# A one-hot of row ends on VectorE: one comparison per 128-edge block with a scalar per partition, in place of two wide broadcast comparisons per tile

## The chip, the cores and the metric

The kernel runs on one core of a Trainium2 chip. The metric is the device time of one execution in microseconds (us), lower is better. Engines are named as in the profile: PE (TensorE matmul), PEld (its weight load), DVE (VectorE), ACT (ScalarE), POOL (GpSimd), SP (SyncE, which here only issues DMAs).

## What is computed

A graph of 4096 nodes with 128 features each and a dense 4096 x 4096 adjacency matrix of 0 and 1 (int32, 64 MiB), with few ones in a row. Two layers stand one behind the other, each on a normalised input and with a residual:

```
h = relu(layernorm(x));  x = x + max over neighbours j of h[j]
h = relu(layernorm(x));  e = h @ W.T
s = leaky_relu(e @ a1 + (e @ a2).T), masked by the adjacency
x = x + relu(softmax(s) @ e)
```

## The kernel before, in words

The 4096 rows are 32 tiles of 128 rows; two tiles make a pair, and a pair is one step of the first stage (16 pairs). SP streams the adjacency in halves of a tile (1024 KB each). The first stage turns each pair of tiles into lists of edges and takes the maximum over neighbours:

- ACT squares each half (`square`, L432), PE packs the bits of the mask into keys (`codes`, L1033), DVE reads the keys (`read_keys`, L655 to L724) into up to 16 neighbours per row, with a count per row.
- DVE makes for each tile a list of at most 640 edges, in 5 blocks of 128 (`spans`, L734 to L747; `lists`, L753 to L793). PE helps with matmuls in `list_ps` (L1115 and L1116). The list of node numbers goes to `idx` (L792), and POOL gathers the rows of `h` by it, nine indirect DMAs per pair (L402).
- Two steps later PE turns the gathered rows (`turn_gathered`, L1043), DVE scans along the edges with a running maximum that is reset at each row's start (`scan_max`, L607), PE turns the scan back (L1049), ACT saves it (`save_scan`, L461), and PE picks from each row's last edge (`pick_ends`, L1059) by a matmul with the one-hot matrix S.
- S is what the change is about. `last_row` holds for each tile and block, in partition p, the number of the row that ends at edge p of that block (1 to 128, 0 if none does). S[p, block, r] is 1 where r + 1 equals it. `row1` is the constant 1, 2, ..., 128 along the free dimension, the same in every partition.

DVE makes S in `row_ends(i, q, u, part)`: part 0 is blocks 0 to 2, part 1 blocks 3 and 4; u is the tile of the pair. `lists(i)` calls it four times for the pair before, i - 1, each time between two instructions of its own chain that wait for one another: (u 0, part 0) ahead of `kpos` (L763), which waits for PE's list matmuls; (u 0, part 1) between `kpos` and `onehot` (L770); (u 1, part 0) between `onehot` and `pick` (L776); (u 1, part 1) ahead of `idx` (L792). DVE runs its instructions in the order of the program. The steps 0 to 5 and 14 onward are written out; steps 6 to 13 are a hardware loop of four turns with two steps each, in which addresses that hang on the step are worked out in registers (FUSED_REGOPS in the trace).

The second stage (after about 305 us) gathers rows of the second layer and does the attention; it doesn't use S.

Of the kernel before, what the change touches and what calls it, by code (L numbers as in the profile page):

```python
# [6 lines left out]
ALU = mybir.AluOpType  # L7
# [3 lines left out]
P = 128  # L11
# [82 lines left out]
def build(nc, x, adj, W, a, consts, out, h_rows, e_rows):  # L94
# [15 lines left out]
    with ctx:  # L110
        def sb(name, shape, dt=F32):
            return ctx.enter_context(nc.sbuf_tensor(name, shape, dt))
# [4 lines left out]
        def sem(name):  # L117
            return ctx.enter_context(nc.semaphore(name))
# [4 lines left out]
        row1 = cst[:, C_ROW1:C_ROW1 + P]  # L123
# [29 lines left out]
        last_row = sb("last_row", [P, T, BLOCKS])  # L153
# [25 lines left out]
        S = sb("S", [P, 2, 2, BLOCKS, P])  # L179
# [66 lines left out]
        ends_made, seg_made, seg_taken = sem("ends_made"), sem("seg_made"), sem("seg_taken")  # L246
# [80 lines left out]
        def tile(buf, t, cols=slice(None)):  # L327

            return buf[:, bass.ds(t, 1), cols].rearrange("p a d -> p (a d)")
# [219 lines left out]
        def _(dve):  # L549
# [59 lines left out]
            def row_ends(i, q, u, part):  # L609

                lo, hi = ((0, 3), (3, BLOCKS))[part]
                last = last_row[:, bass.ds(i * 2 + u, 1), lo:hi].rearrange("p a b -> p b a").broadcast_to([P, hi - lo, P])
                dve.wait_ge(lists_taken, i + 1)
                dve.tensor_tensor(S[:, q, u, lo:hi, :], row1.rearrange("p (a r) -> p a r", a=1).broadcast_to([P, hi - lo, P]),
                                  last, ALU.is_equal).then_inc(ends_made, 1)

            def inverse_std(i):
                dve.wait_ge(std1_made, i + 1)
# [134 lines left out]
            def lists(i, q):  # L753
# [3 lines left out]
                if fill:  # L757
                    row_ends(i - 1, 1 - q, 0, 0)
# [7 lines left out]
                if fill:  # L766
                    row_ends(i - 1, 1 - q, 0, 1)
# [4 lines left out]
                if fill:  # L772
                    row_ends(i - 1, 1 - q, 1, 0)
# [449 lines left out]
```

## Time and profile before

| | us |
|---|---|
| time, median of 3 runs | 511.23 |
| lowest and highest | 509.13, 514.13 |
| span of the profiled execution, first to last instruction | 509.5 |
| DVE busy in it | 390.0 (77%) |
| PE busy | 329.1 (65%) |
| ACT busy | 281.7 (55%) |
| POOL busy | 281.5 (55%) |

The span is that of one execution and lies 1.7 us below the median. Busy shares are over the whole span, in which two stages with different limits follow each other, so what sets the time of the first stage has to be read from that stage alone. A DVE instruction's duration in the trace overlaps the start of the next one; what an instruction costs in a queue that is always full is its pitch, from its start to the start of the next.

### The profile page before, as it was taken

The numbers are of one execution on the slowest core, as the hardware profiler recorded it, in microseconds if no ns is written. First come the engines' busy times: TensorE is split into PE (matmuls) and PEld (weight loads), VectorE is DVE, ScalarE is ACT, GpSimd is POOL, SyncE is SP. The second block draws the span as 40 slices with busy tenths as digits, with TensorE's granted clock in tenths as the row PEclk, the third lists the DMA queues.
The fourth block names the chain that finished last, engine by engine and source line by source line (L and its number), as shares of the span: only waits on it lengthen the run. The fifth ranks groups of instructions, "written<-read, shape, count | busy, mean of one in ns | idle before, by whom it ended". The sixth has DMA issues, their size and how long they took to land. (4 is left out here: it accounts for less than half of the span.)

```text
span 509.5 us, 9762 instructions
## 1 busy us (share of the span) xinstructions
PE 329.1 (65%) x2567; PEld 273.0 (54%) x2567; DVE 390.0 (77%) x1765; ACT 281.7 (55%) x439; POOL 281.5 (55%) x292
## 2 busy tenths in 40 slices
PE   0235468778887778887767654656666656657564
PEld 0224346566666656666655643646555545657453
DVE  5774658999999999999997752576866766777764
ACT  2946687788879777879423230443333533334432
POOL 0004352666655555665566506777777777777760
PEclk9976589999999999989997885598988999897999
DMA  9999989999989999896221211222222222222220
GB/s 278 385 371 404 360 307 380 352 325 339 348 309 324 319 360 319 317 325 223 48 52 43 62 31 45 50 65 64 63 62 62 57 66 63 61 64 61 59 64 16
DMA packets 36316, 95.56 MB, mean 188 GB/s; under 512 B 6848, under 2 KB 23360, under 8 KB 28096
## 3 DMA queue, kind: packets, MB, share of 16 engines
q1 hardware_dynamic: 27072, 76.27, 41.3%
q0 software_dynamic: 9216, 18.97, 15.2%
q8 instruction: 11, 0.18, 0.1%
q14 instruction: 17, 0.14, 0.1%
HBM read 88.89 MB, written 6.32 MB: 187 GB/s over the span
## 5 line engine op out<-in xcount | busy, mean ns | idle before, releaser
L402 POOL DMA_INDIRECT G<-h_rows,idx x144 | 140.1, 973 | 148.7 <-DVE idx L792 97.7
L402 POOL DMA_INDIRECT G<-e_rows,idx x144 | 141.1, 980 | 63.4 <-issue 40.3
L432 ACT ACTIVATE mask<-adj_in,minus_off 128x2048 bf16<-128x2048 int32 x64 | 127.7, 1997 | 12.2 <-DMA adj_in<-in_adj_dram 12.2
L519 ACT ACTIVATE adj_in<-gt_ps 128x640 f32<-128x640 f32 x32 | 22.6, 705 | 109.8 <-PE gt_ps L1147 101.0
L1033 PE MATMUL front_ps<-mask,code_w 128*128 128x256 bf16 x512 | 69.9, 297 | 0.0
L1033 PEld LDWEIGHTS front_ps<-mask,code_w 128*128 128x128 bf16 x512 | 54.5, 106 | 10.0
L607 DVE TENSOR_TENSOR_SCAN scan<-cut,gt_ps 128x640 f32<-128x640 bf16 x32 | 47.4, 1480 | 6.3 <-PE gt_ps L1043 5.8
L461 ACT ACTIVATE scanT<-back_ps 128x640 f32<-128x640 f32 x32 | 22.4, 698 | 53.7 <-PE back_ps L1049 53.7
L1139 PE MATMUL back_ps<-cst,G 128*128 128x128 f32 x160 | 32.5, 328 | 26.2 <-DMA G<-e_rows,idx 25.9
L1155 PE MATMUL seg_ps<-G,adj_in 128*128 128x128 f32 x320 | 46.7, 299 | 1.6 <-ACT adj_in L519 1.6
L1059 PE MATMUL seg_ps<-scanT,S 128*128 128x128 f32 x320 | 44.9, 289 | 1.6 <-ACT scanT L461 1.6
L1139 PE MATMUL front_ps<-cst,G 128*128 128x128 f32 x160 | 29.7, 310 | 24.8 <-DMA G<-e_rows,idx 24.6
L1155 PEld LDWEIGHTS seg_ps<-G,adj_in 128*128 128x128 f32 x320 | 43.5, 213 | 2.1 <-ACT adj_in L519 2.1
L1147 PE MATMUL gt_ps<-cst,adj_in 128*128 128x128 f32 x160 | 27.7, 310 | 23.3 <-DVE adj_in L887 23.3
L1139 PEld LDWEIGHTS back_ps<-cst,G 128*128 128x128 f32 x160 | 24.9, 218 | 32.3 <-DMA G<-e_rows,idx 32.0
L1059 PEld LDWEIGHTS seg_ps<-scanT,S 128*128 128x128 f32 x320 | 39.6, 197 | 2.5 <-ACT scanT L461 2.1
L1139 PEld LDWEIGHTS front_ps<-cst,G 128*128 128x128 f32 x160 | 23.1, 203 | 30.0 <-DMA G<-e_rows,idx 29.4
L1147 PEld LDWEIGHTS gt_ps<-cst,adj_in 128*128 128x128 f32 x160 | 19.4, 156 | 29.4 <-DVE adj_in L887 18.5
L882 DVE CUSTOM_DVE_ANT_0 adj_in<-off,back_ps 128x640 f32<-128x640 bf16 x16 | 13.2, 822 | 27.5 <-PE back_ps L1139 16.3
L882 DVE CUSTOM_DVE_ANT_0 adj_in<-off,front_ps 128x640 f32<-128x640 bf16 x16 | 13.1, 821 | 26.2 <-DVEq L72 26.2
L467 ACT ACTIVATE cut<-back_ps 128x640 bf16<-128x640 f32 x32 | 22.5, 704 | 18.7 <-PE back_ps L1066 18.6
L1049 PE MATMUL back_ps<-cst,scan 128*128 128x128 f32 x160 | 25.2, 291 | 9.8 <-DVE scan L607 9.8
(143 smaller groups left out, 739.7 us busy)
## 6 DMA issues: line engine op xcount, KB each, us to landing
adj_in<-in_adj_dram SPq DMA_DIRECT2D x64, 1024.0 KB, 8.2
G<-h_rows,idx POOLq DMA_INDIRECT x144, 5.9
G<-e_rows,idx POOLq DMA_INDIRECT x144, 2.5
e_rows<-EN SPq DMA_DIRECT2D x16, 130.0 KB, 3.9
X<-in_x_dram SPq DMA_DIRECT2D x4, 512.0 KB, 6.9
h_rows<-H SPq DMA_DIRECT2D x4, 512.0 KB, 9.3
out_dram<-O SPq DMA_DIRECT2D x32, 64.0 KB
cst<-in_constants_dram SPq DMA_DIRECT2D x1, 651.0 KB, 4.9
```

The lines of the kernel that those rows point to most:

```text
L402: pool.indirect_dma_start(out=G[:, q, b, 0:width], out_offset=None, in_=table, in_offset=bass.IndirectOffsetOnAxis(ap=idx[q][:, k:k + 1], ...
L432: act.activation(mask[:, q, u, h * HALF:(h + 1) * HALF], adj_in[:, u, h * HALF:(h + 1) * HALF], ACT.Square, bias=minus_off[:, :], accum_ou ...
L467: act.activation(cut[:, q, u, :], back_ps[:, 0:EDGES], ACT.Copy).then_inc(cut_saved, 1)
L519: act.activation(probT[:, 1 - u, :, :].rearrange("p b d -> p (b d)"), gt_ps[:, 0:EDGES], ACT.Copy).then_inc(probT_saved, 1)
L607: dve.tensor_tensor_scan(scan[:, :], cut[:, q, u, :], gt_ps[:, 0:EDGES], 0.0, ALU.add, ALU.max).then_inc(scanned, 1)
L882: k = link.did(dve.tensor_tensor_reduce(z[:, u, :], off[:, :], tb_ps[u][:, 0:EDGES], 1.0, -3e38, ALU.add, ALU.max, zmax[:, :]))
L1033: ins = pe.matmul(keys, code_w[:, k, :], mask[:, q, u, k * GROUPS:(k + 1) * GROUPS], start=False, stop=(k == BITS - 1))
L1049: ins = pe.transpose(back_ps[:, b * P:(b + 1) * P], scan[:, b * P:(b + 1) * P], ident)
L1059: ins = pe.matmul(seg_ps[:, u * D:(u + 1) * D], S[:, q, u, b, :], scanT[:, u, b, :], start=(b == 0), stop=(b == BLOCKS - 1))
L1139: ins = pe.matmul(tb_ps[u][:, b * P:(b + 1) * P], G[:, q, u * SHARE + b, D:D + 1].broadcast_to([P, P]), ident, start=True, stop=True)
L1147: ins = pe.transpose(gt_ps[:, b * P:(b + 1) * P], prob[:, u, b * P:(b + 1) * P], ident)
L1155: ins = pe.matmul(seg_ps[:, 0:D], probT[:, u, b, :], G[:, q, u * SHARE + b, 0:D], start=(b == 0), stop=(b == BLOCKS - 1))
```

## The change

Each wide comparison (three blocks or two blocks at once, with `row1` and `last_row` both broadcast to the full shape, `tensor_tensor`) becomes one `tensor_scalar` per block: `row1` is the only tensor, and the value to compare with is a scalar per partition, one column of `last_row`. Per tile two instructions become five. The semaphore `ends_made` is still raised once per call, by the last of them; the wait ahead is the same, and so is the place of every call.

```
             def row_ends(i, q, u, part):
 
                 lo, hi = ((0, 3), (3, BLOCKS))[part]
-                last = last_row[:, bass.ds(i * 2 + u, 1), lo:hi].rearrange("p a b -> p b a").broadcast_to([P, hi - lo, P])
                 dve.wait_ge(lists_taken, i + 1)
-                dve.tensor_tensor(S[:, q, u, lo:hi, :], row1.rearrange("p (a r) -> p a r", a=1).broadcast_to([P, hi - lo, P]),
-                                  last, ALU.is_equal).then_inc(ends_made, 1)
+                for b in range(lo, hi):
+                    ins = dve.tensor_scalar(S[:, q, u, b, :], row1, tile(last_row, i * 2 + u, slice(b, b + 1)), None, ALU.is_equal)
+                ins.then_inc(ends_made, 1)
```

## Rows read from the trace of the kernel before

**Rows 1.** The head of the page.
```profile
span 509.5 us, 9762 instructions
```

**Rows 2.** Busy time by stretch: length, each engine's busy us (instructions), clock, DMA share, GB/s.
```profile
120.00:160.00 40.00, 29.96 (x287) 24.52 (x287) 38.10 (x173) 31.97 (x49) 23.13 (x24) 1.00 0.96 340
...
300.00:350.00 50.00, 27.15 (x142) 22.28 (x142) 26.53 (x114) 17.08 (x32) 32.42 (x33) 0.73 0.23 54
```

**Rows 3.** Who waited for whom, 80 to 235 us: us in total, times, longest.
```profile
POOL G L402 <- DVE idx L792: 37.4, 10, 4.3
...
ACT scanT L461 <- PE back_ps L1049: 24.2, 12, 2.4
...
DVE kpos L763 <- PE list_ps L1116: 3.2, 11, 0.4
...
SPq L345 <- ACT mask L432: 110.9, 41, 4.7
```

**Rows 4.** Groups of DVE instructions by line and shape: busy us, mean ns, idle before.
```profile
L614 DVE TENSOR_TENSOR S<-cst,last_row 128x384 f32<-128x384 f32 x32 | 17.7, 552 | 0.0
...
L614 DVE TENSOR_TENSOR S<-cst,last_row 128x256 f32<-128x256 f32 x32 | 13.5, 422 | 0.2 <-issue 0.2
...
L918 DVE TENSOR_SCALAR num<-num,dn 128x128 f32<-128x128 f32 x32 | 9.1, 285 | 0.1
...
L569 DVE TENSOR_SCALAR H<-X,rstd,nmr 128x128 f32<-128x128 f32 x16 | 4.3, 343 | 0.0
...
L589 DVE TENSOR_SCALAR code_w<-cst 128x128 bf16<-128x128 f32 x16 | 2.3, 223 | 0.2 <-DVE nmr L562 0.2
```

**Rows 5.** DVE in order of time, one step in the loop: start us, us, instruction.
```profile
153.96 0.55 DVE L614 TENSOR_TENSOR S<-cst,last_row 128x384 f32<-128x384 f32 x1
154.78 0.17 DVE L763 TENSOR_TENSOR kpos<-cst,list_ps 128x10 f32<-128x10 f32 x1 [0.27 <-PE list_ps L1116]
154.93 0.43 DVE L614 TENSOR_TENSOR S<-cst,last_row 128x256 f32<-128x256 f32 x1
155.27 0.32 DVE L770 TENSOR_TENSOR onehot<-cst,kpos 128x160 f32<-128x160 f32 x1
155.50 0.55 DVE L614 TENSOR_TENSOR S<-cst,last_row 128x384 f32<-128x384 f32 x1
155.97 0.31 DVE L776 TENSOR_TENSOR pick<-onehot,list_ps 128x160 f32<-128x160 f32 x1
```

**Rows 6.** DVE in order of time, at other places: runs of TENSOR_SCALAR (merged, xcount).
```profile
19.82 1.57 DVE L589 TENSOR_SCALAR code_w<-cst 128x128 bf16<-128x128 f32 x11
...
25.66 2.13 DVE L569 TENSOR_SCALAR H<-X,rstd,nmr 128x128 f32<-128x128 f32 x8
...
152.47 0.68 DVE L742 TENSOR_SCALAR ge_s<-iota_e,start 128x640 f16<-128x640 f16 x2
...
354.02 0.29 DVE L918 TENSOR_SCALAR num<-num,dn 128x128 f32<-128x128 f32 x1
354.23 0.38 DVE L868 TENSOR_SCALAR off_e<-iota_e,end 128x640 bf16<-128x640 f16 x1
```

**Rows 7.** DVE in order of time, ends of the first stage: waits after the comparisons.
```profile
65.00 0.76 DVE L655 MAX8 top<-front_ps 128x8 f32<-128x256 f32 x2 [3.59 <-PE front_ps L1033]
...
289.79 1.49 DVE L607 TENSOR_TENSOR_SCAN scan<-cut,gt_ps 128x640 f32<-128x640 bf16 x1 [2.25 <-PE gt_ps L1043]
```

**Rows 8.** Single lines of code: duration ns min/median/max, first and last start.
```profile
L614 DVEq FUSED_REGOPS  x28: 57/65/93, 138.7 to 247.9; - x28
...
L742 DVE TENSOR_SCALAR ge_s<-iota_e,start x32: 380/382/605, 38.8 to 272.8; 128x640 f16<-128x640 f16 x32
```

**Rows 9.** In order of time: the last gather of two steps, and one `kpos`.
```profile
109.49 1.26 POOL L402 DMA_INDIRECT G<-h_rows,idx  x1 [0.30 <-issue]
...
110.29 0.17 DVE L763 TENSOR_TENSOR kpos<-cst,list_ps 128x10 f32<-128x10 f32 x1 [0.35 <-PE list_ps L1116]
...
153.29 1.05 POOL L402 DMA_INDIRECT G<-h_rows,idx  x1 [0.30 <-issue]
```

## The prediction

> **What bounds the kernel now.** I read the page's head first, for the span of the profiled execution, 509.5 us [rows 1]. The times of the runs have a median of 511.23 us, 1.7 us above it. The terms below are differences made within the profiled execution, so I add them to 509.5 for its span and to 511.2 for the median.
>
> Then busy time by stretch, because the shares of the whole span mix two stages. In the first stage DVE works 38.10 of 40 us (95%), PE 29.96, ACT 31.97, POOL 23.13; in the second stage DVE works 26.53 of 50 us [rows 2]. The touched code runs in the first stage only, so the question is whether DVE's 95% really sets its length, or whether the DMA engines do, which show a share of 0.96 in the same stretch.
>
> The table of waits answers that. Between 80 and 235 us, SP holds back its adjacency loads for 110.9 us because ACT has not yet released a buffer; ACT waits 24.2 us for PE's turned-back scan, which comes behind DVE's scan; POOL waits 37.4 us for DVE's `idx` [rows 3]. Three queues wait on DVE, directly or by one more engine, and ACT has no wait for an adjacency load in this stretch. DVE itself waits there for little: 3.2 us in 11 waits of `kpos` for PE's list matmuls, about 0.29 us each [rows 3]. So the loads are busy but early, and a microsecond added to DVE's queue in a step is a microsecond added to the step, except where it lies in front of that one wait.
>
> **What the change removes.** Four `tensor_tensor` per step, two of 128x384 and two of 128x256, 64 in all, mean 552 and 422 ns [rows 4]. A duration overlaps the next start, so the price in a full queue is the pitch. The wide one starts at 155.50 and `pick` behind it at 155.97: 0.47 us. The narrow one starts at 154.93 and `onehot` at 155.27: 0.34 us [rows 5]. Per tile 0.81 us.
>
> **What it adds.** Per tile five `tensor_scalar` of 128x128 f32 with one scalar per partition. The trace has no such comparison, but three neighbours of the same size:
> - no scalar per partition, only an immediate: L589, eleven in 1.57 us with 223 ns for the last, so (1.57 - 0.223) / 10 = 0.135 us pitch [rows 4, 6]. This is the lower bound.
> - two scalars per partition: L569, eight in 2.13 us with 343 ns for the last, so (2.13 - 0.343) / 7 = 0.255 us [rows 4, 6]. This is the upper bound.
> - one scalar per partition and an immediate: L918, f32 to f32 like the new one, 285 ns, followed by the next start after 354.23 - 354.02 = 0.21 us [rows 4, 6]. The middle of the two bounds is 0.195.
>
> I take 0.20 us, since L918 has the same size, type and number of scalars. What is cheaper in the new form (half the time per element, as the flat 0.135 for 128 columns against 0.34 for 256 shows) is more than eaten up by a fixed price per instruction plus about 0.06 us for fetching the scalar, paid five times and not twice.
>
> Against this stands a rule of the Trainium skill. Its page "VectorE: DVE Perf Modes", section "The TRN2 errata", prices an SBUF-to-SBUF instruction at 58 cycles plus elements over the mode's speed-up, at 0.96 GHz. It gives 0.46 and 0.33 us for the two old forms, near the rows' pitches, but 0.127 us for the new one (an estimate, with f32 at twice the rate), near L589 and far from L918: the formula has no term for the scalar. By it the change would gain about 3 us; by the row it loses.
>
> **The sum, group by group.** A group of three costs 3 x 0.20 = 0.60 for 0.47, so +0.13; a group of two 0.40 for 0.34, so +0.06. The four groups of a step are:
> - tile 0, part 0, ahead of `kpos`. It starts at 153.96; the queue would be free at 153.96 + 0.47 = 154.43, yet `kpos` starts at 154.78 because it waits for PE [rows 5]. That is 0.35 us of slack, so +0.13 costs nothing. The work that hides it is PE's list matmuls; without that cover it would cost 0.13 x 14 = 1.8 us more.
> - tile 0, part 1: +0.06. Tile 1, part 0: +0.13. Tile 1, part 1: +0.06. Each stands between dependent instructions and was long enough before to cover their latency (DVE shows no idle time behind them [rows 5]), so its growth is paid in full: 0.25 us per step.
>
> How many steps pay: the comparisons run in 16 steps. After those of the first, DVE idles 3.59 us for PE at 65.00; after those of the last, 2.25 us at 289.79 [rows 7]. There the growth vanishes. 14 steps remain: 14 x 0.25 = 3.5 us. What is behind the grown groups is `idx`, hence POOL's gathers, but these have 37.4 us of idle time over 10 steps [rows 3]; in the last paying step their later start goes on into the tail, and is counted in the 14.
>
> Edits at no cost: the semaphore rises once per group as before, the wait on `lists_taken` is for work of the step before, PE reads S a step later, and no DMA is touched. In the loop each instruction with an address from the step has a register operation of 57 to 93 ns on DVE's sequencer [rows 8], 28 seen for the 32 old ones. The new code has ten per step for four. One of 65 ns is shorter than a pitch of 0.20 us, so I take it as hidden by the comparison in front of it.
>
> The sum: 509.5 + 3.5 = 513.0 us for the span, 511.2 + 3.5 = 514.7 us for the median.
>
> **The rivals.**
>
> *Hidden anyway, no change.* If the step is set by the transfers (share 0.96 [rows 2]), the growth falls into slack elsewhere: 511.2 us. Against it: SP's 110.9 us of waiting for a buffer [rows 3]. Chance 0.15.
>
> *The scalar is fetched for nothing.* If the new comparison costs only what L589 does, groups of three change by 0.405 - 0.47 = -0.065 and groups of two by 0.27 - 0.34 = -0.07; the first one's gain goes into the wait for PE, the other three give -0.205 per step, times 14: -2.9, so 508.3 us. For it: nothing but L589; against it: L569, L918, and the pair of L742, 0.68 us for two of 382 ns, so 0.30 us pitch although its elements are 16 bit [rows 6, 8]. It is what the page's formula above gives. Chance 0.10.
>
> *The sequencer becomes the limit in the loop.* Six register operations more per step, if none is hidden: 6 x 0.065 x 8 loop steps = 3.1 us on top of the 3.5: 517.8 us. It decides from the point where a register operation plus the issue of one comparison takes longer than 0.20 us. For it: `onehot` starts only 0.34 us after a group of two, so the sequencer is never far ahead; against it: 65 ns leave it 0.13 us per instruction. Chance 0.12.
>
> *DVE and POOL block each other.* A `tensor_scalar` may be held while POOL writes a gather. For it: of the 32 `ge_s` comparisons of L742, which run beside gathers, the longest takes 0.605 us; against it: their median is 0.382 with a shortest of 0.380 [rows 8]. If every comparison were held until the gather beside it ends: in the loop the last gather ends at 153.29 + 1.05 = 154.34, the first group would start 0.38 late, end 154.34 + 0.60 = 154.94, and delay `kpos` (154.78) by 0.16, in 8 steps 1.3 us. Outside the loop the last gather runs to 109.49 + 1.26 = 110.75; the group ends at 111.35, 1.06 later than `kpos` starts now (110.29) [rows 5, 9]; five such steps cost 5.3 us. Together 6.6 on top of 3.5: 521.3 us, slower. The Trainium skill has this as a rule: "SBUF — State Buffer", section "Who interferes with whom", says that DVE's two-port modes and GpSimd lock each other out for a whole instruction. Rows 8 show a hold in single instructions only, and not in the median. Chance 0.10.
>
> **How the numbers follow.** The forecast, chance 0.53, is 514.7 us; its own range is 512 to 517.5, from pitches of 0.18 to 0.22 and the spread of the runs. With the bounds of the pitch over all paying groups: 0.135 gives 508.3; 0.255 gives 0.17 + 0.295 + 0.17 = 0.635 per step (the first group's 0.295 still fits into the slack of 0.35), times 14 is 8.9, so 520.1. The range 508 to 520 holds the forecast and the first three rivals and leaves out the lock. One per cent of 511.2, about what a measurement here can tell from no change, is 5.1 us: faster means under 506.1, slower over 516.3. Faster: half of the cheap-scalar case by run-to-run spread, 0.05. Slower: most of the lock (0.09) and of the sequencer (0.10), and the upper tail of the forecast (0.06): 0.25. Within 1%: 0.70.
>
> **What would show it.** In the profile of the changed kernel the comparisons should last about 285 ns, 160 of them, a pitch of 0.20 within a group; DVE's wait at `kpos` should shrink by about 0.13 us per step, and the time from `kpos` to `idx` grow by 0.25. The first gather of the second stage should start 3 to 4 us later, and the second stage should be as long as before. Wrong would be: a pitch of 0.14 or of 0.26; idle time of DVE marked as issue between the comparisons (sequencer); single comparisons above 0.4 us beside gathers (lock); or a larger DVE share with the steps unchanged, with ACT then waiting for adjacency loads (transfers).

## The result, and the profile after

The changed kernel takes 516.2 us (median of 6 runs, 514.43 to 518.5) against 511.37 us for the kernel before in the same comparison. The ratio is 1.0073 with a 95% interval of 1.0038 to 1.0107: slower by 1.9 to 5.5 us, 3.7 at the middle (the two medians lie 4.8 apart): about 1% at most, but not zero. The forecast was 514.7 us with a range of 508 to 520. The profiled execution has a span of 512.6 us, for which 513.0 was forecast.

The head of the page after:

```profile
span 512.6 us, 9906 instructions
```

The groups of DVE instructions after, by line and shape (busy us, mean ns, idle before), answer to [rows 4]; the comparisons of `spans` stand with them:

```profile
L614 DVE TENSOR_SCALAR S<-cst,last_row 128x128 f32<-128x128 f32 x160 | 36.8, 289 | 0.0
...
L742 DVE TENSOR_SCALAR ge_s<-iota_e,start 128x640 f16<-128x640 f16 x32 | 12.1, 423 | 0.0
```

The comparisons fell from 552 and 422 ns to 289 ns each, but there are 160 and not 64, and their busy time rose from 17.7 + 13.5 = 31.2 us to 36.8 us. One step in the loop, DVE in order of time, answers to [rows 5]:

```profile
155.44 0.69 DVE L614 TENSOR_SCALAR S<-cst,last_row 128x128 f32<-128x128 f32 x3
156.27 0.17 DVE L763 TENSOR_TENSOR kpos<-cst,list_ps 128x10 f32<-128x10 f32 x1
156.42 0.48 DVE L614 TENSOR_SCALAR S<-cst,last_row 128x128 f32<-128x128 f32 x2
156.82 0.32 DVE L770 TENSOR_TENSOR onehot<-cst,kpos 128x160 f32<-128x160 f32 x1
157.05 0.67 DVE L614 TENSOR_SCALAR S<-cst,last_row 128x128 f32<-128x128 f32 x3
157.64 0.32 DVE L776 TENSOR_TENSOR pick<-onehot,list_ps 128x160 f32<-128x160 f32 x1
...
158.55 0.48 DVE L614 TENSOR_SCALAR S<-cst,last_row 128x128 f32<-128x128 f32 x2
158.95 0.17 DVE L792 TENSOR_SCALAR idx<-red 128x10 int32<-128x10 f32 x1
```

A group of two now takes 156.82 - 156.42 = 0.40 us where it took 0.34; a group of three 157.64 - 157.05 = 0.59 where it took 0.47; the last group 158.95 - 158.55 = 0.40. From the first comparison to `kpos` it is 0.83 us, as before (0.82): the group ahead of `kpos` grew in the shadow of its wait for PE. From `kpos` to `idx` it is 2.68 us; before it was 2.44 (to 157.22, shown further down).

The waits between 80 and 235 us answer to [rows 3] (us in total, times, longest); the first row is one of the kernel before that [rows 3] doesn't have, the others are of the changed kernel:

```profile
POOL G L402 <- PE gt_ps L1043: 11.9, 1, 11.9
```

```profile
POOL G L402 <- PE gt_ps L1043: 34.5, 7, 10.3
...
POOL G L402 <- DVE idx L792: 12.5, 3, 4.2
...
DVE kpos L763 <- PE list_ps L1116: 0.9, 4, 0.2
```

The wait of `kpos` is shorter, but not by as much as 3.2 and 0.9 us say: the view leaves out waits under 0.15 us, and in the loop they are now shorter than that. In the loop step above the wait is 156.27 - 155.44 - 0.69 = 0.14 us where it was 0.27; over the same 11 steps the idle time ahead of `kpos` went from 3.2 to 1.9 us, or 0.12 per step. POOL still idles; the name of what ended its idle time changed, and the idle time itself hardly did (34.5 + 12.5 = 47.0 us, before 37.4 + 11.9 = 49.3). Where the second stage begins, the first of its gathers on POOL (the kernel before first, then the changed one; start us, us):

```profile
307.54 0.95 POOL L402 DMA_INDIRECT G<-e_rows,idx  x1 [18.27 <-DMA e_rows<-EN]
```

```profile
310.92 0.95 POOL L402 DMA_INDIRECT G<-e_rows,idx  x1 [16.52 <-DMA e_rows<-EN]
```

It starts 3.38 us later, and from there to the end of the span it is 202.0 us before and 201.7 after. In these two executions the whole difference arises in the first stage.

### The profile page after: what moved, and what is told of

It reads as the page before. It is cut to its first block and busy times, and to the rows that moved or that the text cites. A ratio compares the mean times of both kernels' runs of the same rounds, so it can differ in the third digit from the quotient of the medians.

```text
span 512.6 us, 9906 instructions
## 1 busy us (share of the span) xinstructions
PE 332.2 (65%) x2567; PEld 274.9 (54%) x2567; DVE 396.6 (77%) x1861; ACT 281.2 (55%) x439; POOL 280.4 (55%) x292
## 5 line engine op out<-in xcount | busy, mean ns | idle before, releaser
L1033 PE MATMUL front_ps<-mask,code_w 128*128 128x256 bf16 x512 | 71.6, 301 | 0.0
L1139 PE MATMUL front_ps<-cst,G 128*128 128x128 f32 x160 | 31.0, 321 | 22.3 <-DMA G<-e_rows,idx 22.2
L1059 PE MATMUL seg_ps<-scanT,S 128*128 128x128 f32 x320 | 43.3, 282 | 1.6 <-ACT scanT L461 1.6
L1059 PEld LDWEIGHTS seg_ps<-scanT,S 128*128 128x128 f32 x320 | 38.1, 191 | 2.5 <-ACT scanT L461 2.1
L1139 PEld LDWEIGHTS front_ps<-cst,G 128*128 128x128 f32 x160 | 24.7, 217 | 27.5 <-DMA G<-e_rows,idx 27.3
L614 DVE TENSOR_SCALAR S<-cst,last_row 128x128 f32<-128x128 f32 x160 | 36.8, 289 | 0.0
```

Of the source, the lines that this page charges most:

```text
L614: ins = dve.tensor_scalar(S[:, q, u, b, :], row1, tile(last_row, i * 2 + u, slice(b, b + 1)), None, ALU.is_equal)
L1033: ins = pe.matmul(keys, code_w[:, k, :], mask[:, q, u, k * GROUPS:(k + 1) * GROUPS], start=False, stop=(k == BITS - 1))
L1059: ins = pe.matmul(seg_ps[:, u * D:(u + 1) * D], S[:, q, u, b, :], scanT[:, u, b, :], start=(b == 0), stop=(b == BLOCKS - 1))
L1139: ins = pe.matmul(tb_ps[u][:, b * P:(b + 1) * P], G[:, q, u * SHARE + b, D:D + 1].broadcast_to([P, P]), ident, start=True, stop=True)
```

## The experiments

Three theories were set against one another. A: DVE's queue sets the step, and the price of the change is the pitch of the comparisons in three of the four groups (a fixed price per instruction plus the fetch of a scalar, five times and not twice). B: the sequencer is the price (register operations for ten addresses per step and not four). C: comparisons and POOL's gathers hold each other up.

### The scalar taken away (e1_imm)

```
-  ins = dve.tensor_scalar(S[:, q, u, b, :], row1, tile(last_row, i * 2 + u, slice(b, b + 1)), None, ALU.is_equal)
+  ins = dve.tensor_scalar(S[:, q, u, b, :], row1, 1.0, None, ALU.is_equal)
```

> The changed kernel with an immediate (1.0) in place of the scalar per partition; S then holds no row ends, so the maximum over neighbours is left out of the result. Theory A (each comparison pays for fetching its scalar, and DVE's queue sets the step): pitch falls from 0.20 to 0.135 us, kpos to idx from 2.68 to about 2.24 us (before: 2.44), time about 2.9 us under the kernel before, 508.4 us, ratio 0.994. Theory B (five instructions instead of two are what costs, by fixed price or sequencer, with the fetch free): stays near the changed kernel, ratio 1.005 to 1.007. Theory C (two-port comparisons and POOL's gathers block each other): the same 160 two-port instructions, so ratio stays at 1.005 to 1.007 with longer ge_s comparisons.

Measured: 509.48 us, ratio 0.9974 (0.9943 to 1.0004). DVE in order of time, in a step outside the loop:

```profile
109.01 0.36 DVE L614 TENSOR_SCALAR S<-cst 128x128 f32<-128x128 f32 x2
109.28 0.32 DVE L770 TENSOR_TENSOR onehot<-cst,kpos 128x160 f32<-128x160 f32 x1
109.51 0.49 DVE L614 TENSOR_SCALAR S<-cst 128x128 f32<-128x128 f32 x3
109.92 0.32 DVE L776 TENSOR_TENSOR pick<-onehot,list_ps 128x160 f32<-128x160 f32 x1
```

Two comparisons take 0.27 us, three 0.41: a pitch of 0.135, as L589 had in [rows 6]. The same instruction with the scalar has (0.67 - 0.281) / 2 = 0.195. So the scalar costs 0.06 us each time, and with it gone the five instructions are cheaper than the two wide ones. (This is read outside the loop because in the loop the address of the scalar goes too, and with it a register operation; there `kpos` to `idx` fell to 2.13 us, below the 2.24 expected.) Of the first steps outside the loop two fell by 0.19 us, from 14.30 and 14.34 to 14.11 and 14.15, near the 0.205 that the rival had worked out; the one between them took 14.61, with a stall that is taken up under "The sum" below. The time fell by less than the expected 2.9 us: 1.3 by the ratio, and the interval goes from 2.9 less to 0.2 more. In the loop part of the gain came back as idle time ahead of the next step's first MAX8, 0.40 and 0.69 us after `idx` in turn, where the kernel before has about 0.17 and 0.57.

### The same five blocks with tensor_tensor (e2_tt5)

```
-  ins = dve.tensor_scalar(S[:, q, u, b, :], row1, tile(last_row, i * 2 + u, slice(b, b + 1)), None, ALU.is_equal)
+  ins = dve.tensor_tensor(S[:, q, u, b, :], row1, tile(last_row, i * 2 + u, slice(b, b + 1)).broadcast_to([P, P]), ALU.is_equal)
```

> Five tensor_tensor of 128x128 per tile, the values broadcast as before, in place of five tensor_scalar. Theory A: 384 columns cost 0.47 and 256 cost 0.34, so 128 cost about 0.21 us: nearly the pitch of the scalar form (0.20) by other means, kpos to idx 2.7 us, ratio 1.006 to 1.009 to the kernel before. Theory C (the two-port mode of tensor_scalar is what hurts): falls back towards the kernel before, ratio 1.000 to 1.003, and ge_s comparisons not longer than before.

Measured: 516.4 us, ratio 1.0095 (1.0066 to 1.0125). DVE in order of time, in a step outside the loop:

```profile
111.35 0.49 DVE L614 TENSOR_TENSOR S<-cst,last_row 128x128 f32<-128x128 f32 x2
111.75 0.32 DVE L770 TENSOR_TENSOR onehot<-cst,kpos 128x160 f32<-128x160 f32 x1
111.99 0.69 DVE L614 TENSOR_TENSOR S<-cst,last_row 128x128 f32<-128x128 f32 x3
112.59 0.32 DVE L776 TENSOR_TENSOR pick<-onehot,list_ps 128x160 f32<-128x160 f32 x1
```

Two take 0.40 us and three 0.60: the two-stream form of 128 columns has a pitch of 0.20. `kpos` to `idx` is 2.59 us outside the loop and 2.72 in it (the changed kernel: 2.55 and 2.68), that is 0.04 more over seven comparisons. Between these two forms there is almost no difference at this size; the number of instructions makes the loss. Theory C, as an explanation of the main loss, falls: the instruction is the one of the kernel before, only in five pieces, and the loss is the same. `ge_s` was held as in the changed kernel, too (mean 418 ns for 423), so that doesn't hang on the form of the comparisons either.

### Fixed addresses for the scalars (e3_static)

```
-  last_row = sb("last_row", [P, T, BLOCKS])
+  last_row = sb("last_row", [P, 2, 2 * BLOCKS])
...
-  ... tile(last_row, i * 2 + u, slice(b, b + 1)) ...
+  ... last_row[:, q, u * BLOCKS + b:u * BLOCKS + b + 1] ...
...
-  dve.tensor_tensor(pair(last_row, i).rearrange("p a b -> p (a b)"), lastm[:, :], LB[:, :, 17], ALU.mult)...
+  dve.tensor_tensor(last_row[:, q, :], lastm[:, :], LB[:, :, 17], ALU.mult)...
```

> The changed kernel with last_row kept for two pairs only, at fixed addresses, so that the ten comparisons of a loop step need no register operation. Theory A: the register operations are hidden behind comparisons of 0.20 us but for the first of a group (0.05 us each, some 3 per step in 8 loop steps): at most 1.5 us under the changed kernel, 514.5 to 516.2 us, ratio 1.004 to 1.007. Theory B' (the sequencer limits the loop): 3 us or more under the changed kernel, ratio 1.001 or less.

Measured: 513.85 us, ratio 1.0047 (1.0013 to 1.008), in the band of theory A; the loss of the changed kernel stays, with at most some 1.5 us taken off. A loop step:

```profile
155.63 0.17 DVE L763 TENSOR_TENSOR kpos<-cst,list_ps 128x10 f32<-128x10 f32 x1
...
158.19 0.16 DVE L792 TENSOR_SCALAR idx<-red 128x10 int32<-128x10 f32 x1
```

`kpos` to `idx` in the loop falls from 2.68 to the 2.56 that it is outside the loop, so ten register operations per step cost 0.12 us, the same 0.12 that four cost before (2.44 and 2.32): what shows is about 0.04 us for each of the three groups, not for each operation. Idle time ahead of the next MAX8 takes part of it back.

### Each group made twice (e4_twice)

```
+  for b in range(lo, hi):
+      dve.tensor_scalar(S2[:, q, u, b, :], row1, tile(last_row, i * 2 + u, slice(b, b + 1)), None, ALU.is_equal)
   for b in range(lo, hi):
```

> Each group of comparisons of the changed kernel made twice, first into a second buffer that nobody reads. Theory A (a DVE step): the three exposed groups grow by 0.40 + 0.60 + 0.40, the one ahead of kpos by 0.60 of which about 0.2 is still hidden: 1.8 us per step times 14 is 25 us, about 541 us, ratio 1.057. If the transfers set the step: well under 10 us more than the changed kernel.

Measured: 540.08 us, ratio 1.0591 (1.0533 to 1.0649); 23.9 us over the changed kernel, or 1.7 us for each of 14 steps. This says that DVE sets the step: what is put into its queue comes out at the end almost one for one. That the adjacency loads set no limit below this either is shown by e11_flat_wide, further down, whose steps are shorter than those of the kernel before.

### The cover taken away (e8_uncovered)

```
-  row_ends(i - 1, 1 - q, 0, 0)       # ahead of kpos
...
+  row_ends(i - 1, 1 - q, 0, 0)       # behind kpos
   row_ends(i - 1, 1 - q, 0, 1)
```

> The changed kernel with the group of tile 0, part 0 moved from ahead of kpos to behind it. Theory A (it was hidden by DVE's wait for PE's list matmuls): kpos starts as long after ge_e as before, 1.63 us, its wait for PE shows as 0.8 to 0.9 us of idle time, and kpos to idx grows by the group's whole 0.60 us: times 14 is 8.4 us over the changed kernel, about 524.6 us, ratio 1.024 to 1.027. If the group was not hidden: kpos earlier by 0.6 us and no change against the changed kernel, ratio 1.007.

Measured: 524.57 us, ratio 1.0251 (1.0191 to 1.0311), 8.4 us over the changed kernel. DVE in order of time, outside the loop:

```profile
111.46 0.17 DVE L761 TENSOR_TENSOR kpos<-cst,list_ps 128x10 f32<-128x10 f32 x1 [0.82 <-PE list_ps L1115]
111.54 1.06 DVE L614 TENSOR_SCALAR S<-cst,last_row 128x128 f32<-128x128 f32 x5
112.52 0.32 DVE L769 TENSOR_TENSOR onehot<-cst,kpos 128x160 f32<-128x160 f32 x1
```

`kpos` now idles 0.82 us for PE, and behind it the five comparisons take 0.98 us at a pitch of 0.195. The first group of a step was free where it stood.

### Wider and earlier, from the kernel before (e5_wide_first, e6_wide_static, e7_before_static)

If fewer instructions are cheaper and 0.82 us ahead of `kpos` are free, tile 0 can be made there by a single comparison of five blocks, and the two groups of tile 1 take the places behind `kpos` and `onehot`. e6 adds the fixed addresses of e3, e7 has the fixed addresses alone.

```
-  lo, hi = ((0, 3), (3, BLOCKS))[part]
+  lo, hi = ((0, BLOCKS), (0, 3), (3, BLOCKS))[part]
...
   row_ends(i - 1, 1 - q, 0, 0)       # ahead of kpos: all of tile 0
-  row_ends(i - 1, 1 - q, 0, 1)       # behind kpos
+  row_ends(i - 1, 1 - q, 1, 2)
-  row_ends(i - 1, 1 - q, 1, 0)       # behind onehot
+  row_ends(i - 1, 1 - q, 1, 1)
-  row_ends(i - 1, 1 - q, 1, 1)       # ahead of idx
...
-  pe.wait_ge(ends_made, i * 4 + u * 2 + 2)
+  pe.wait_ge(ends_made, i * 3 + u * 2 + 1)
```

> The kernel before with the whole of tile 0 made by one tensor_tensor of 128x640 ahead of kpos, and the two groups of tile 1 moved up by one place (behind kpos, behind onehot); nothing fills the place ahead of idx. Theory A (what stands ahead of kpos is hidden by PE's list matmuls up to 0.82 us, and fewer, wider comparisons save the fixed price): 640 columns take 0.47 + 0.27 = 0.74 us, all of it hidden; kpos to idx falls from 2.44 to about 2.18 us (0.34 saved, some 0.08 of waiting between dependent instructions bared), times 14 is 3.6 us, 507.7 us, ratio 0.993; at most half of it if the loop's sequencer gives it back, 0.997. Theory 'a step is not set by this stretch': ratio 0.999 to 1.001.

> As e5_wide_first, and last_row at fixed addresses for two pairs, so that no comparison needs a register operation. Theory A: another 0.05 us for each of two groups in 8 loop steps, about 1 us under e5_wide_first, ratio 0.991 to 0.996.

> The kernel before with last_row at fixed addresses for two pairs and nothing else. Kpos to idx in the loop falls from 2.45 to the 2.32 of the steps outside it, 0.13 us in 8 steps is 1.0 us: ratio 0.998; 1.000 if the loop's own register work then shows elsewhere (in the first MAX8 of a step, say).

Measured: e5 511.32 us, ratio 1.0008 (0.9981 to 1.0035); e6 509.21 us, 0.9922 (0.9894 to 0.9951); e7 511.58 us, 0.9994 (0.9965 to 1.0023). In e5 the stretch won what was expected, `kpos` to `idx` 2.20 us in the loop and 2.10 outside (before 2.44 and 2.32), and the time did not follow. A loop step of e5:

```profile
169.59 0.17 DVE L763 TENSOR_TENSOR kpos<-cst,list_ps 128x10 f32<-128x10 f32 x1
...
171.78 0.17 DVE L790 TENSOR_SCALAR idx<-red 128x10 int32<-128x10 f32 x1
...
172.22 0.76 DVE L655 MAX8 top<-front_ps 128x8 f32<-128x256 f32 x2 [0.16 <-issue]
```

MAX8 starts 0.44 us behind `idx`, in every other step 0.83 us; in the kernel before about 0.17 and 0.57. Here is the longer one of the kernel before:

```profile
157.22 0.17 DVE L792 TENSOR_SCALAR idx<-red 128x10 int32<-128x10 f32 x1
...
157.83 0.76 DVE L655 MAX8 top<-front_ps 128x8 f32<-128x256 f32 x2 [0.37 <-issue]
```

The engine waits there for nothing else that the profile shows. What its sequencer does around that gap stands under the source line of the loop (L300; kernel before, 142 to 173 us; duration ns min/median/max, first and last start):

```profile
L300 DVEq COMPARE_BRANCH  x1: 72/72/72, 157.2 to 157.2; - x1
L300 DVEq FUSED_REGOPS  x1: 85/85/85, 157.5 to 157.5; - x1
```

It takes the loop's branch beside `idx` and does the loop's register work 0.3 us later, ahead of MAX8. In e9, below, which has neither, MAX8 starts 0.15 us behind `idx` in every step from the third on. Outside the loop MAX8 starts 0.21 us behind `idx` in e5, and there the steps did fall, from 14.34 to 14.18. So in the loop something other than the engine limits DVE. e7 says the same: its `kpos` to `idx` fell from 2.44 to 2.32 us in the loop as expected, MAX8 came 0.08 us later behind `idx`, and the time did not change. e6 came out better than its trace explains: its loop steps are only 0.1 us shorter than those of e5. That part stays open.

### DVE's loop written out (e9_flat_before, e10_flat_after, e11_flat_wide)

The same three kernels (before, changed, e5) with DVE's steps 6 to 13 written out; the other engines keep their loops.

```
-  steps(dve, step, PAIRS + 4, LEAD, 2)
+  steps(dve, step, PAIRS + 4, PAIRS - 2, 2)
```

> The kernel before with DVE's first-stage loop written out (steps 6 to 13 too), the other engines as before. If the loop steps are longer than the others (15.2 us to 14.35 us) because DVE's sequencer works out addresses and branches, all steps come to 14.35 us: 8 x 0.85 is 6.8 us less, 505 us, ratio 0.987. If the loop steps are longer for another reason (the loads, say): ratio 0.997 to 1.000.

> The changed kernel with DVE's loop written out. Theory A (the price of the change is its pitch in three groups, not register work): still 14 x 0.23 = 3.2 us above e9_flat_before, about 508.5 us, ratio 0.993 to 0.995. Theory B (register operations of the ten comparisons): as e9_flat_before within 1 us.

> The kernel of e5_wide_first with DVE's loop written out. If the loop's sequencer gave back what e5_wide_first had won between kpos and idx, it is now kept: steps 0.16 us shorter than in e9_flat_before (14.18 to 14.34 in the steps outside the loop), 14 of them 2.2 us, about 503 us, ratio 0.981 to 0.984. If something else gave it back: as e9_flat_before.

Measured: e9 504.57 us, ratio 0.9871 (0.9837 to 0.9905); e10 506.08 us, 0.9913 (0.9886 to 0.9941); e11 499.93 us, 0.9794 (0.9759 to 0.9829). `kpos` and `idx` of one step and the `idx` of the next, DVE in order of time, in e9, e10 and e11:

```profile
154.29 0.17 DVE L764 TENSOR_TENSOR kpos<-cst,list_ps 128x10 f32<-128x10 f32 x1 [0.35 <-PE list_ps L1117]
...
156.61 0.17 DVE L793 TENSOR_SCALAR idx<-red 128x10 int32<-128x10 f32 x1
...
170.94 0.17 DVE L793 TENSOR_SCALAR idx<-red 128x10 int32<-128x10 f32 x1
```

```profile
152.81 0.17 DVE L764 TENSOR_TENSOR kpos<-cst,list_ps 128x10 f32<-128x10 f32 x1 [0.24 <-PE list_ps L1117]
...
155.36 0.16 DVE L793 TENSOR_SCALAR idx<-red 128x10 int32<-128x10 f32 x1
...
169.92 0.16 DVE L793 TENSOR_SCALAR idx<-red 128x10 int32<-128x10 f32 x1
```

```profile
150.59 0.17 DVE L764 TENSOR_TENSOR kpos<-cst,list_ps 128x10 f32<-128x10 f32 x1
...
152.69 0.17 DVE L791 TENSOR_SCALAR idx<-red 128x10 int32<-128x10 f32 x1
...
166.87 0.17 DVE L791 TENSOR_SCALAR idx<-red 128x10 int32<-128x10 f32 x1
```

From `kpos` to `idx` it is 2.32, 2.55 and 2.10 us, from `idx` to `idx` 14.33, 14.56 and 14.18. Without the loop every step of e9 from the third on takes 14.29 to 14.35 us, ten of the thirteen of e10 14.53 to 14.61 (the others 14.77 to 15.04), every one of e11 14.12 to 14.18. The difference between e9 and e10, 0.23 us per step, is the price of the change with everything else still: theory A's 0.25. There are no register operations of comparisons left in these steps, so theory B is not that price. The whole times wouldn't have settled it: e10 lies 1.5 us above e9 by the medians and 2.1 by the ratios, between the 3.2 of theory A and the 1 of theory B. In the traces the steps from the third to the sixteenth `idx` add 4.1 us (190.31 and 186.24), but the third `idx` itself comes 2.9 us earlier in e10 (82.07 and 85.00). Ahead of it executions whose code there is the same differ by 1 to 2 us (before and e9 83.98 and 85.00, changed and e10 84.07 and 82.07, e5 and e11 83.51 and 81.86), so the steps are the better measure. And e11 keeps what e5 lost: the loop had given it back. Its ratio is 2% under the kernel before. Of the 4.6 us between e9 and e11, 13 steps account for 2.0 (186.24 and 184.20 us from the third to the sixteenth `idx`); most of the rest lies ahead of the third pair (85.00 and 81.86 us to its `idx`) and is more than the 1 to 2 us seen there between executions of the same code, so it stays open.

## Why the prediction was right, point by point

**DVE sets the step: right.** e4_twice added 23.9 us for 25 expected. The rival "hidden anyway" falls with it.

**The pitch: right.** 0.20 us was taken from L918 between the bounds 0.135 and 0.255; 0.195 to 0.20 was measured. One reading beside it doesn't hold: 0.135 us for 128 columns against 0.34 for 256 doesn't show half the time per element, since a price per instruction is in both (the two-stream form has 0.20, 0.34 and 0.47 us for 128, 256 and 384 columns, about 0.07 and 0.13 for every 128). The sum doesn't use it. The lower bound is a real instruction too, and e1_imm shows what separates them: the scalar. The Trainium skill's formula ("VectorE: DVE Perf Modes", "The TRN2 errata") gives 0.127 us, an estimate; it fits the comparison with an immediate (0.135) and not the one with a scalar per partition (0.195), so here the trace decides.

**The first group costs nothing: right.** The stretch from the first comparison to `kpos` stayed at 0.82 to 0.83 us, and e8_uncovered put a price of 8.4 us on taking the cover away. The wait at `kpos` shrank by about 0.12 us per step, for 0.13 forecast.

**The three other groups, 0.25 us per step: right,** 0.24 in the loop, 0.23 outside.

**The register operations: right in what was asked, too narrow in what was not.** Those of the comparisons are hidden but for the first of a group. The trace has 76 of them now:

```profile
L614 DVE TENSOR_SCALAR S<-cst,last_row x160: 264/281/455, 59.2 to 291.0; 128x128 f32<-128x128 f32 x160
L614 DVEq FUSED_REGOPS  x76: 57/57/93, 139.9 to 251.5; - x76
```

But the prediction treated all 14 steps alike, and they aren't: the loop's steps last 15.1 to 15.4 us and the others mostly 14.34, and e9 shows that the loop form of DVE's program costs that difference (6.8 us by e9's expectation, 6.6 by its ratio). Two neighbouring loop steps are 1.77 us longer than two of e9: 0.49 of it stands ahead of MAX8 beside the branch, 0.22 is a held `ge_s`, and the rest are delays of 0.04 to 0.12 us at some ten instructions of a step. What the branch and what the register operations cost of this was not taken apart. A gain in the engine's time is therefore given back in the loop, in part in e1 and whole in e5, while a loss is paid. Had the forecast been a gain, it could have missed for this reason.

**The lock: a small part, not the forecast's.** Some comparisons were held, up to 455 ns in the row above, but in the loop and at the end they are those of the first group of a step, beside the last gather, where it costs nothing; the later groups run while POOL is idle, but for single ones. What did grow are `ge_s` comparisons, which the change doesn't touch: mean 402 before, 423 after, 0.02 x 32 = 0.7 us. With the loop written out they have next to none: one of 426 ns in e10, none at all in e9:

```profile
L743 DVE TENSOR_SCALAR ge_s<-iota_e,start 128x640 f16<-128x640 f16 x32 | 10.8, 381 | 0.0
```

So a hold hangs on where a step happens to stand against the gathers, and the traces before and after show where: of the eleven `ge_s` over 400 ns ten began 0.49 to 0.64 us behind the start of the gather beside them and ended 0.15 us behind its end (the eleventh, of 425 ns, began just ahead of one). Those that began less than 0.49 us into a gather, or 0.73 us and later, took their 0.38 us. The Trainium skill's rule ("SBUF — State Buffer", "Who interferes with whom") has the mechanism, an exclusive lock for a whole instruction. This case agrees in part: a held comparison does wait for the end of the gather, but 18 of the 26 in the changed kernel that overlapped a gather were not held.

**The sum.** From the third to the last `idx` the first stage grew from 193.19 to 198.23 us, 5.0 us in 13 steps (kernel before, then changed):

```profile
83.98 0.17 DVE L792 TENSOR_SCALAR idx<-red 128x10 int32<-128x10 f32 x1
...
277.17 0.17 DVE L792 TENSOR_SCALAR idx<-red 128x10 int32<-128x10 f32 x1
```

```profile
84.07 0.17 DVE L792 TENSOR_SCALAR idx<-red 128x10 int32<-128x10 f32 x1
...
282.30 0.16 DVE L792 TENSOR_SCALAR idx<-red 128x10 int32<-128x10 f32 x1
```

The three groups account for 3.0 of them (0.25 x 13 = 3.25 forecast; the fourteenth step lies ahead of the third `idx`, where executions differ by more than it). The rest is four small things that the prediction did not have, less 0.2 in smaller ones: 0.7 for the holds of `ge_s`, 0.4 ahead of MAX8 in the loop, 0.7 in the last two steps (half of it a wait for PE's list matmuls, half ahead of a scan, marked as issue), and about 0.4 in one stall between the fourth and the fifth `idx`, in order of time:

```profile
103.47 0.43 DVE L630 TENSOR_TENSOR X<-X,agg 128x256 f32<-128x256 f32 x1 [0.35 <-issue]
```

e1, e2, e3 and e10 have that stall at the same instruction; the kernels with wide comparisons don't, and neither does e8, which has the same instructions in another order. So it goes with the number and places of the instructions and not with their form; what it waits for the profile doesn't say, and it wasn't tried. Then the tail between the last `idx` and the second stage was 1.75 us shorter than in the execution before (28.62 and 30.37 us). The difference stands at its front. In the 8 us around the last `idx`, from 5 us ahead of it, PE's granted clock was 0.59 before and 0.99 after:

```profile
272.00:280.00 8.00, 6.75 (x50) 5.08 (x49) 4.80 (x24) 3.13 (x8) 4.01 (x5) 0.59 0.12 30
```

```profile
277.00:285.00 8.00, 4.33 (x48) 3.21 (x48) 6.76 (x29) 3.40 (x8) 3.34 (x4) 0.99 0.17 44
```

(Busy time by stretch, kernel before and changed kernel; the clock is the third number from the end.) And the first scan behind the last `idx` waited 2.71 us for PE before, 0.84 after, so that it began 2.95 us behind `idx` and then 1.08:

```profile
280.12 1.49 DVE L607 TENSOR_TENSOR_SCAN scan<-cut,gt_ps 128x640 f32<-128x640 bf16 x1 [2.71 <-PE gt_ps L1043]
```

```profile
283.38 1.49 DVE L607 TENSOR_TENSOR_SCAN scan<-cut,gt_ps 128x640 f32<-128x640 bf16 x1 [0.84 <-PE gt_ps L1043]
```

That the low clock had made PE late there is likely, and was not tried; over the whole tail the mean clock is 0.84 in both executions, and in the other traces tails of 28.2 to 31.7 us occur. The agreement of the spans, 512.6 for 513.0, is thus partly a matter of two errors of opposite sign; the medians, 4.8 us apart and uncertain by 1.8 either way, hold the 3.5 of the forecast, and the cleanest measure of the change is the 0.23 us per step between e9 and e10.

## What to carry to other kernels

In a queue that is always full, price an instruction by its pitch and take the pitch from a neighbour with the same number of scalars per partition: five small instructions of 0.195 us lost to two wide ones of 0.47 and 0.34, since each pays for its scalar and a price per instruction (an estimate of 0.07 us, from the 0.20, 0.34 and 0.47 us of the two-stream form). Ask of each place in the queue whether a wait stands behind it; there work is free up to the length of that wait. Moving wide work there, with one instruction fewer, took 0.15 us off each step (e11 against e9), and neither form with one block per instruction that makes S took anything off. Where an engine's program runs in a hardware loop, compare its steps with the ones written out before hoping for a gain: here the loop gave back what the engine had won (e5), and writing it out was worth more than either form of the comparison (e9, 1.3%).

## What the runs showed of the hardware that was not expected

A scalar per partition costs DVE 0.06 us per instruction (pitch 0.195 against 0.135 for the same instruction with an immediate), which makes a one-scalar comparison of 128 f32 columns as dear as a two-stream one (0.20). DVE's program in a hardware loop, with addresses worked out in registers, took 15.1 to 15.4 us for a step that takes 14.33 us written out; of the 1.77 us that this makes in two steps only 0.37 is marked as issue, ahead of one MAX8; most of the rest are delays of 0.12 us and less at some ten instructions of a step, too short to be listed as waits. A 16-bit comparison of 640 columns that began 0.49 to 0.64 us into a gather of POOL was held until 0.15 us behind its end (0.46 to 0.61 us for 0.38); but for one of 425 ns, those that began earlier or later were not.
